# Turns moved between value products and third unit, and norm work of batch one spread over other slots of batch two

### Which function is being tuned?

```python
# x: 16 x 512 x 128; 16 heads of 64; 16 experts of 64, top 4, 2 shared
x = x + layernorm(attention(layernorm(x)))
x = x + layernorm(moe(layernorm(x)))
# attention:
q, k = rmsnorm(x @ Wq) * q_w, rmsnorm(x @ Wk) * k_w          # per head
gate = softplus(einsum(k, u / |u|) / 8)
bias = -max(i - j, 0) * softplus(omega) * slope * gate[j]     # causal
y = softmax(q @ k.T / 8 + bias) @ (x @ Wv) @ Wproj
# moe: sigmoid scores, 2 of 4 groups, top 4 experts, weights normed, times 2.5;
# silu(x @ gate_w.T) * (x @ up_w.T) @ down_w.T, summed by weight, plus shared
```

### Which lines change?

It does four things. The pieces xT and xnT, and in the first slot of all tq and tk, are turned after the value products and ahead of the third unit of scores, on TensorE, and their copies on ScalarE ahead of the third unit's exponentials; ScalarE writes the high half first, and VectorE waits for both copies. In batch two, chunks of the second group (qk1) move to slots 0 and 1, the last two behind the projection in slot 1. The statistics of the attention norm (lna) stand directly behind the projection, its application at the end of slot 1, and the alibi columns in slot 2 instead of slot 3. xnT moves from the end of slot 3 into slot 4, and the router product behind the first gate and up. Two scalings of batch two stay at their place in slot 1, since the rule for late ones now looks at the pair's own group.

```diff
@@ the lists of pieces
-    [("tq", 5), ("tk", 5), ("xT", 0), ("ty", 3), ("qk0", 0), ("qk0", 1), ("qk0", 2)],
+    [("xT", 0), ("tq", 5), ("tk", 5), ("qk0", 0), ("ty", 3), ("qk0", 1), ("qk0", 2)],
...
 SECOND_SLOTS = [
-    [("tq", 1), ("tk", 1), ("qk1", 0), ("ty", 7), ("qk1", 1), ("qk1", 2)],
-    [("tq", 2), ("tk", 2), ("qk1", 3), ("proj", 0), ("ty", 0), ("qk1", 4), ("qk1", 5)],
-    [("tq", 3), ("tk", 3), ("qk1", 6), ("ty", 1), ("qk1", 7), ("v1", 0), ("v1", 1)],
-    [("tq", 4), ("tk", 4), ("v1", 2), ("ty", 2), ("al", 1), ("v1", 3), ("xnT", 0)],
-    [("tq", 5), ("tk", 5), ("route", 0), ("gate", 0), ("up", 0), ("ty", 3), ("gate", 1), ("up", 1), ("gate", 2), ("up", 2)],
+    [("tq", 1), ("tk", 1), ("qk1", 0), ("ty", 7), ("qk1", 1), ("qk1", 2), ("qk1", 3)],
+    [("tq", 2), ("tk", 2), ("qk1", 4), ("ty", 0), ("qk1", 5), ("proj", 0), ("qk1", 6), ("qk1", 7)],
+    [("tq", 3), ("tk", 3), ("v1", 0), ("ty", 1), ("v1", 1)],
+    [("tq", 4), ("tk", 4), ("v1", 2), ("ty", 2), ("al", 1), ("v1", 3)],
+    [("xnT", 0), ("tq", 5), ("tk", 5), ("gate", 0), ("up", 0), ("ty", 3), ("route", 0), ("gate", 1), ("up", 1), ("gate", 2), ("up", 2)],
...
+def ahead_of_third_unit(t, m):
+
+    kinds = ("tq", "tk") if (t, m) == (0, 0) else ("xT", "xnT")
+    return [p for p in others(t, m) if p[0] in kinds]
+
+
+def behind_third_unit(t, m):
+
+    return [p for p in others(t, m) if p not in ahead_of_third_unit(t, m)]
...
@@ ScalarE (xnT in the same way as xT)
                     else:
+                        act.activation(xT_hi[:, :], bank(t, kind)[:, :], ACT.Copy).then_inc(xT_hi_ready, 1)
                         act.activation(xT[:, :], bank(t, kind)[:, :], ACT.Copy).then_inc(xT_copied, 1)
-                        act.activation(xT_hi[:, :], bank(t, kind)[:, :], ACT.Copy).then_inc(xT_hi_ready, 1)
...
                 for m in range(PAIRS):
                     for k in range(3):
+                        if k == 2:
+                            for kind, i in ahead_of_third_unit(t, m):
+                                piece(t, kind, i)
                         exps(t, m, k, 0)
                         exps(t, m, k, 1)
                     if m == 2:
                         softplus(t, 0, 1)
-                    for kind, i in others(t, m):
+                    for kind, i in behind_third_unit(t, m):
                         piece(t, kind, i)
...
@@ VectorE
-                    late_scale = any(is_q for g, is_q in done_in(t, m))
+                    late_scale = any(is_q and g == pair // (PAIRS // 2) for g, is_q in done_in(t, m))
...
                             if t == 1 and m == 3:
-                                alibi_columns(t, 0, 1)
                                 ln_apply("ln2", normed, rows(x1), t, -1)
                             if t == 1 and m == 2:
-                                ln_apply("lna", normed, rows(normed), t, -1)
+                                alibi_columns(t, 0, 1)
                                 dve.wait_ge(ln_out["lna"], nth(t, -1, 1, 0))
                                 dve.tensor_tensor(x1[:, :, :], normed[:, :, :], xres[:, :, :], ALU.add).then_inc(x1_ready, 1)
                                 dve.wait_ge(x1_ready, nth(t, -1, 1, 0))
                                 ln_statistics("ln2", rows(x1), t, -1)
+                        if kind == "proj":
+                            dve.wait_ge(proj_copied, 1)
+                            ln_statistics("lna", rows(normed), t, -1)
+                    if t == 1 and m == PROJ_SLOT:
+                        ln_apply("lna", normed, rows(normed), t, -1)
...
-                    if t == 1 and m == PROJ_SLOT:
-                        dve.wait_ge(proj_copied, 1)
-                        ln_statistics("lna", rows(normed), t, -1)
```

More of the change, by code:

```diff
@@ L439, in build @@
             "v0": (v_ready, N_V, lambda i: i), "v1": (v_ready, N_V, lambda i: NT + i),
-            "xT": (xT_hi_ready, 1, lambda i: i), "proj": (proj_copied, 1, lambda i: i),
-            "xnT": (xnT_hi_ready, 1, lambda i: i), "route": (route_tanh, 1, lambda i: i),
+            "xT": (xT_copied, 1, lambda i: i), "proj": (proj_copied, 1, lambda i: i),
+            "xnT": (xnT_copied, 1, lambda i: i), "route": (route_tanh, 1, lambda i: i),
             "gate": (gate_used, NB, lambda i: i), "up": (up_used, NB, lambda i: i),
@@ L785, in piece @@
                     else:
+                        act.activation(xT_hi[:, :], bank(t, kind)[:, :], ACT.Copy).then_inc(xT_hi_ready, 1)
                         act.activation(xT[:, :], bank(t, kind)[:, :], ACT.Copy).then_inc(xT_copied, 1)
-                        act.activation(xT_hi[:, :], bank(t, kind)[:, :], ACT.Copy).then_inc(xT_hi_ready, 1)
                 if kind == "xnT":
                     act.wait_ge(xnT_turned, nth(t, off, 1, 0))
+                    act.activation(xnT_hi[:, :], bank(t, kind)[:, :], ACT.Copy).then_inc(xnT_hi_ready, 1)
                     act.activation(xnT[:, :], bank(t, kind)[:, :], ACT.Copy).then_inc(xnT_copied, 1)
-                    act.activation(xnT_hi[:, :], bank(t, kind)[:, :], ACT.Copy).then_inc(xnT_hi_ready, 1)
                 if kind == "route":
@@ L909, in free_bank @@
                     s_, per, num = consumed[kind0]
-                    if (t0, kind0) == (-1, "xT"):
-                        s_ = xT_copied
                     pe.wait_ge(s_, nth(t0, offset(t0, kind0, i0), per, num(i0)))
@@ L1591, in piece @@
                     dve.wait_ge(xT_hi_ready, nth(t, off, 1, 0))
+                    if t >= 0:
+                        dve.wait_ge(xT_copied, nth(t, off, 1, 0))
                     turned = bank(t, kind) if t == -1 else xT
@@ L1595, in piece @@
                     dve.wait_ge(xnT_hi_ready, nth(t, off, 1, 0))
+                    dve.wait_ge(xnT_copied, nth(t, off, 1, 0))
                     dve.tensor_tensor(xnT_lo[:, :], xnT[:, :], xnT_hi[:, :].bitcast(F32),
```

### What did one profiled run look like?

One profiled execution on the slowest core, in us unless ns is written; L12 is line 12 of the kernel. 1 busy time (PEld: TensorE's weight loads), 2 busy tenths in 40 slices (PEclk: granted clock), 3 DMA queues, 4 the chain that ended last, 5 costly groups with the idle time before them and its releaser, 6 DMA issues.

```text
span 262.7 us, 6673 instructions; the slowest of 8 cores (261.0 to 262.7 us)
## 1 busy us (share of the span) xinstructions
PE 230.0 (88%) x2675; PEld 189.1 (72%) x2675; DVE 174.3 (66%) x494; ACT 141.7 (54%) x309; POOL 51.8 (20%) x114
## 2 busy tenths in 40 slices
PE   0697999998959999799999957999889999999892
PEld 0485677875847787487988745868576988999692
DVE  2789386688555768927515894296997448579854
ACT  2487687776456977458446663555454320433220
POOL 2450942402010220210204120202020204100142
PEclk9998899999979999999999995999999999999997
DMA  5796001000000000000000000000000000000011
GB/s 131 237 275 203 5 2 40 2 2 1 2 0 2 4 1 2 0 2 2 2 0 2 2 1 2 1 2 2 0 2 0 4 2 0 0 2 0 4 40 40
DMA packets 5550, 6.76 MB, mean 26 GB/s; under 512 B 1200, under 2 KB 3632, under 8 KB 5520
## 3 DMA queue, kind: packets, MB, share of 16 engines
q1 hardware_dynamic: 5168, 6.06, 8.0%
q10 hardware_dynamic: 352, 0.28, 0.3%
HBM read 5.82 MB, written 0.52 MB: 24 GB/s over the span
## 4 chain that ended last, share of the span: by engine, by line
PE 60%; DVE 23%; ACT 8%; issue 5%; POOL 2%; DMA 1%; POOLq 0%; DVEq 0%; ACTq 0%
PE ps_work L973 13%; PE ps_scores L942 13%; PE ps_work L916 6%; PE ps_work L918 4%; PE ps_work L917 4%; DVE qk L1400 4%; PE ps_scores L950 4%; PE ps_work L1112 3%; DVE q_lo L1373 3%; PE ps_work L1054 3%; ACT probs L687 3%; ACT q_hi L697 2%; PE ps_work L923 2%; DVE k_lo L1380 2%; PE ps_work L1177 2%
## 5 line engine op out<-in xcount | busy, mean ns | idle before, releaser
L687 ACT ACTIVATE probs<-ps_scores 128x384 f32<-128x384 f32 (+1 forms) x96 | 43.5, 530 | 39.2 <-PE ps_scores L950 39.2
L574 POOL TENSOR_SCALAR_AFFINE_SELECT probs<-probs 128x384 f32<-128x384 f32 x64 | 24.4, 415 | 123.9 <-ACT probs L687 123.9
L973 PE MATMUL ps_work<-v,probs 128*64 128x66 f32 x1280 | 40.9, 223 | 0.0
L973 PEld LDWEIGHTS ps_work<-v,probs 128*64 128x64 f32 x1280 | 38.6, 138 | 2.7 <-issue 2.6
L916 PE MATMUL ps_work<-w_lo,xT_hi 128*128 128x512 f32 x48 | 24.1, 501 | 8.5 <-DVE xT_lo L1593 2.9
L1387 DVE TENSOR_REDUCE ssq<-sq 128x8 f32<-128x512 f32 x32 | 21.2, 682 | 12.6 <-ACT sq L749 12.2
L942 PE MATMUL ps_scores<-q_lo,k_hi 64*128 64x256 f32 (+2 forms) x128 | 29.1, 451 | 0.5 <-ACT probs L687 0.5
L1373 DVE SCALAR_TENSOR_TENSOR q_lo<-ps_work,wqk,q_hi 128x512 fp32r<-128x512 f32 x16 | 12.0, 750 | 25.7 <-ACT q_hi L697 25.7
L749 ACT ACTIVATE sq<-ps_work 128x512 f32<-128x512 f32 x32 | 19.4, 605 | 7.3 <-PE ps_work L918 4.6
L942 PE MATMUL ps_scores<-q_hi,k_lo 64*128 64x256 f32 (+2 forms) x128 | 21.2, 327 | 0.0
L1400 DVE TENSOR_TENSOR qk<-qk,rms 128x512 f32<-128x512 f32 x32 | 21.0, 697 | 0.2
(11 more groups left out here) (212 smaller groups left out, 468.5 us busy)
## 6 DMA issues: line engine op xcount, KB each, us to landing
hT<-in_gate_up_T SPq DMA_DIRECT2D x3, 256.0 KB, 6.9
dn<-in_down_T SPq DMA_DIRECT2D x1, 576.0 KB, 9.8
xin<-in_x SPq DMA_DIRECT2D x2, 256.0 KB, 3.4
hT<-in_Wk SPq DMA_DIRECT2D x2, 256.0 KB, 5.9
hT<-in_Wq SPq DMA_DIRECT2D x2, 256.0 KB, 7.8
probs<-in_WkT SPq DMA_DIRECT2D x1, 512.0 KB, 7.5
hT<-in_Wv SPq DMA_DIRECT2D x2, 256.0 KB, 8.7
wp<-in_Wproj SPq DMA_DIRECT2D x1, 512.0 KB, 9.9
```

What stands on the lines that cost most here:

```text
L574: last = pool.affine_select(out=v, in_=v, compare_op=ALU.is_ge, fill=0.0, base=0, pattern=[[0, len(cols)], [1, P]], channel_multiplier=-1)
L687: act.activation(pr[2 * (m % 2) + b][:, c0:c0 + n], ps_s[(3 * m + k) % 2][b][:, skipped:skipped + n], ACT.Exp).then_inc(exp_ready, 1)
L973: last = pe.matmul(y[rows_, i * P:i * P + VW], pr[h % 4][:, at:at + P // 2], vg[g][:, j, c:c + VW], start=(j == 0), stop=(j == i))
```

### How fast was the old version?

| what | us |
|---|---|
| median of 3 runs (lowest, highest) | 265.61 (264.39, 272.05) |
| the profiled execution | 264.46 |
| its span, slowest core (cores 261.0 to 262.7) | 262.7 |
| TensorE matmul busy | 230.0 (88%) |
| VectorE busy | 174.3 (66%) |
| ScalarE busy | 141.7 (54%) |
| GpSimd busy | 51.8 (20%) |

### What did the forecast say?

TensorE was taken to bound the kernel where the change acts. Removing 2.9 + 1.3 + 4.2 + 2.3 + 0.3 = 11.0 us and giving back 3.3 left net 7.7, from 265.6 to 258.0 us, range 254.8 to 262.0.

### Faster or slower?

Faster: a run takes 2.8% less time than it did.

The changed kernel takes 257.38 us (median of 4 runs, 256.76 to 258.73). The ratio to the kernel before, in runs of the same state, is 0.9719, with a 95% interval of 0.9644 to 0.9795: about 2.8% faster. The profiled execution took 256.76 us with a span of 255.0 on its slowest core, where it was 264.46 and 262.7.

What follows compares the result with a forecast made beforehand.

Steps and rivals of the forecast that it cites:

- That the time goes with TensorE's queue, and a stop cured is not met again: Where the change acts, TensorE's queue sets each slot's time, longer only where it stands still or runs at the lower clock.
- the way to a slower kernel: Copies delay exponentials, VectorE paces every batch-two slot, a microsecond's bank wait each, near 267 us; 3% for over 2% slower.
- The low clock, 1.3 us behind the first stop and 2.3 behind the second: After the input's and alibi columns' stops in turn, TensorE runs at 1.2 GHz; curing them removes 1.3 and 2.3 us.
- The input's low half no longer waits behind the pair's: Batch two's input, turned before the third unit, gets its low half before the pair's; the 2.9 us stop goes.
- the exponentials behind two copies: The third unit's exponentials stand behind two copies of ScalarE, giving back 0.4 us.
- What batch two gives back: Returning q_lo waits about 0.7 us in each of two slots, first gate's bank about 1.0, VectorE's crowding 0.5.
- the waits for q_lo come again, about 0.7 each in two: Ring-bank waits, 2.0 us in four stops before, return in two slots that lost slack to projection and alibi turn.
- The first gate's bank: The first gate needs its bank a piece earlier, giving back about 1.0 us.
- crowding: VectorE is crowded in slots two and three, giving back 0.5 us.
- the columns being made a slot earlier: Batch two's alibi columns are made a slot earlier, so their turn waits for nothing; the 4.2 us stop goes.
- The first slot: Turning pair one ahead in the very first slot hides about 0.3 us.

### Why was the prediction right?

**The main cause** is that two long stops of TensorE in batch one's and batch two's slots are gone, and with each the low clock that followed it. Before, TensorE waited 2.9 us for the low half of the next batch's input and 4.2 us for the alibi columns; after, for neither. The slot of the input fell from 13.73 to 10.04 us (mean of 8 cores), the five slots of batch two from the projection to behind the alibi turn from 64.50 to 60.90. These 7.3 us are nearly all of the 8.05 us by which the mean span fell. Split by cause, 2.6 us is the stop in the input's slot, 1.6 us the stop at the alibi turn net of all that came back, 3.1 us the low clock behind the two stops, 0.44 us the first slot and 0.32 us the tail. With the input turn alone the kernel took 261.26 us, with batch two's parts alone 261.56, against 264.94: the gains do not overlap.

**That the time goes with TensorE's queue, and a stop cured is not met again: right.** The stretches ahead of, between and behind the two places kept their mean lengths within 0.02 us (30.70, 31.01 and 32.49 us), and with the input turn alone the alibi stop kept its 4.2 us. VectorE is busy 68% of the span and never became the pace, so the way to a slower kernel, a wait in every slot of batch two and 267 us, did not happen.

**The low clock, 1.3 us behind the first stop and 2.3 behind the second: right for the core that it was read from, a little high for the mean.** The profile before had a granted clock of 0.84 and 0.66 in those stretches of its slowest core, a mix of 2.4 and 1.2 GHz. With idle products put into both stops, which lets no piece start earlier, the clock stayed at 1.00 and the two stretches took 12.62 and 62.5 us instead of 13.73 and 64.50: 1.1 and 2.0 us on average, 1.3 and 2.4 on the slowest core, which the forecast went by. The average hides a spread: behind the input stop six cores of eight lost 1.3 to 1.5 us and two nothing; behind the alibi stop every core lost, four 1.3 to 1.5 and four 2.4 to 2.8. So of the 8.05 us, 3.1 was clock behind the two stops. The 0.3 in the tail is clock again, and luck: two cores met the low clock there after the change and four before, and nothing was changed in that stretch. The Trainium skill ("TensorE: Matmul & The Clock Gate", Part 1) says that the low clock is the default and activity releases it; the run with idle products agrees, for activity was all that it added. The same page of the Trainium skill ("Wait — 56ns, not 53.3ns?") states about 427 ns from start to start of products of 512 columns at the low level and 216 at the high one. The trace before has 0.43 us (the products from 76.76 to 78.89 us) and 0.23 us (79.23 to 79.46), so the lower level agrees and the upper figure is slightly longer here.

**The input's low half no longer waits behind the pair's: right.** Forecast 2.9 less 0.4 for the exponentials behind two copies, measured 13.73 - 10.04 less 1.1 of clock, or 2.6 us. The 0.4 fits as a sum only: TensorE waits for nothing in that slot now, exponentials included, and the 0.3 us between 2.9 and 2.6 is in no wait that the trace names. Two things make the gain. With the input first in its list but still turned behind the third unit the stretch took 11.08 us instead of 12.62 at the upper clock, so 1.54 us comes from the order on ScalarE and VectorE, and 1.04 us from the turn ahead of the third unit.

**What batch two gives back: close as a sum by luck, sized wrongly in its terms.** The forecast gave back 2.9 us there of the 4.2 and 2.3; measured without the clock, the stretch fell by 62.5 - 60.9 = 1.6 us, so 2.6 of the 4.2 came back. The step that failed is "the waits for q_lo come again, about 0.7 each in two", 1.4 us (q_lo is the low half of the turned q, which VectorE writes as it reads the bank): they grew by 0.2 us (2.1 to 2.3), with another 0.2 at the alibi turn's bank and 0.2 for k_lo. The first gate's bank was forecast at 1.0 us, and the wait for it grew by 0.5 (0.24 to 0.73); crowding, forecast at 0.5, showed as a 0.39 us wait of scores for exponentials. These waits make 1.5 us; the other 1.1 is in no wait that the list names. About half of it lies in slots 0 to 2, which the moved chunks lengthened by 1.2 us, 0.6 of it waits, and most of the rest in slot 3. That the chunks have a price of their own was not in the sum.

**What makes room for the alibi columns was not seen.** The forecast put the gain down to the columns being made a slot earlier. That move alone gave 263.78 us, 0.3%: the stop of 4.2 us turned into waits of 1.9 us for exponentials and 1.3 us for the second norm. On the three cores whose clock stayed up the five slots then took 62.45 us, against 62.5 with the stop left in and filled with idle products: apart from the clock the move alone gained next to nothing, and its 1.8 us in the mean was nearly all clock. ScalarE stood 4.03 us for mean squares that VectorE, now with 2 us of columns and the whole norm in that slot, made last; the next exponentials are behind this in ScalarE's order. The rest of the gain comes from applying the attention norm a slot earlier (1.11 us out of the crowded slot; ScalarE's wait fell to 2.90 and that of the scores to 0.8) and from turning the second norm a slot later, ahead of the third unit, where nobody waits for it. With these two in, and the chunks in their old slots, the five slots took 60.58 us: 1.9 less. They were only run together, and with the later router product and the rule for late scalings; what each is worth alone is read from these waits, not measured.

**The chunks beside the projection brought nothing.** With them back in their old slots and all else changed the five slots took 60.58 us instead of 60.90, and the kernel 258.03 us, not to be told from 257.38. The move lengthens slots 0 to 2 by 1.2 us, and slot 3 gets back only 0.9 (10.24 to 9.36 us). The 0.3 us between the two is the same on all 8 cores.

**The first slot: right, a little small.** 0.3 forecast, 0.44 measured: the pair's turns now stand in the 0.5 us in which the third unit waited for exponentials.

### What carries over to other kernels?

Price a stop of TensorE by its wait and by the clock behind it: here 2.9 us of standing still cost up to 1.5 us more and 4.2 us up to 2.8, and a look at one core shows only one draw of that. To tell the two prices apart, fill the stop with products whose results are overwritten and compare the stretch. A move to an earlier slot pays only as far as the engine that does it has room there: before moving one thing in, list what stands behind it in that engine's order and which other engine's queue hangs on it (here mean squares, then the exponentials, then the scores). When a change has several parts, run the plausible helper without its part: the spread chunks looked like the enabler and cost 0.3 us of their stretch, too little to see in the kernel's time.

### What did the runs show of the hardware that was not expected?

The low clock is not a fixed price of a stop. The same 2.9 us stop cost two cores nothing and six cores 1.3 to 1.5 us in one execution, and a stop of 1.37 us left the clock at 1.00 on core 7 and the stretch at 11.08 us on all eight. In the tail the stretch behind the last value products takes 47.7 us on some cores and 49.1 to 49.4 on others (once 50.7), in every kernel that was run (four cores of eight before, two of eight after), with a granted clock of 0.83 from 235 to 245 us in the long ones of the changed kernel, as in the first of these windows:

```profile
235.00:245.00 10.00, 8.90 (x50) 7.67 (x50) 7.29 (x26) 1.93 (x6) 2.87 (x5) 0.83 0.01 2
235.00:245.00 10.00, 8.98 (x66) 7.95 (x67) 7.53 (x29) 1.89 (x5) 3.06 (x6) 1.00 0.04 13
```

Both are of the changed kernel: core 4, the slowest at 255.0 us, and core 2 at 252.8. Both cores wait 1.0 us for VectorE's products in that stretch, so the stop alone does not decide it; what picks the cores stays open. It matters for reading results: the slowest core after the change is one that met this in the tail, and the slowest before was one that had not, so the difference of the two profiled spans (7.7 us) is less than that of the means (8.05 us).
